# Two first loads moved to ScalarE's queue, and three small transfers made one

## What was changed

SyncE's queue now begins with x of group 0, then the gate's bias row. The constants and, behind them, the columns are issued at the start of ScalarE's program, on ScalarE's queue. The three transfers of one row each into `gate_three` are one transfer of three rows, and TensorE waits for 16 counts in place of 48. The lists of steps of the engines and all arithmetic are the same.

```diff
--- before.py
+++ after.py
@@ -363,10 +363,8 @@
                 sp.dma_start(past[:, part, :], past_d[h]).then_inc(past_loaded[h], 16)
 
 
-            sp.dma_start(cols_sb[:, :], cols_d).then_inc(cols_in, 16)
+            load_x(0)
             sp.dma_start(gate_row[:, :], gate_row_d).then_inc(gate_row_in, 16)
-            sp.dma_start(const[:, :, :], const_d).then_inc(const_in, 16)
-            load_x(0)
             load_past(0)
             load_past(1)
             sp.dma_start(win_raw, win_d).then_inc(win_in, 16)
@@ -374,8 +372,7 @@
             sp.dma_start(win_rows[:, :, :], win_rows_d).then_inc(win_rows_in, 16)
             sp.dma_start(gain_rows[:, :], gain_rows_d).then_inc(gain_rows_in, 16)
             sp.wait_ge(gate_row_split, 4)
-            for part in range(3):
-                sp.dma_start(gate_three[part:part + 1, :], gate_parts[:, part, :]).then_inc(gate_three_in, 16)
+            sp.dma_start(gate_three[:, :], gate_parts[:, :, :]).then_inc(gate_three_in, 16)
             load_x(1)
             sp.dma_start(wout_raw[:, :], wout_d).then_inc(wout_in, 16)
             sp.dma_start(coup[:, :], coup_d).then_inc(coup_in, 16)
@@ -605,7 +602,7 @@
                     for t in range(ST):
                         last = nc.tensor.matmul(ps_gate[:, t, :], xT[:, b, c, t * P:(t + 1) * P], wgate_raw[:, c, :],
                                                 start=(c == 0 and t == 0), stop=False, skip_group_check=True)
-                pe.wait_ge(gate_three_in, 48)
+                pe.wait_ge(gate_three_in, 16)
                 for t in range(ST):
                     last = nc.tensor.matmul(ps_gate[:, t, :], ones_three[:, :], gate_three[:, :], start=False, stop=True,
                                             skip_group_check=True)
@@ -770,6 +767,8 @@
                 return nc.scalar.activation(dst, src, ACT.Identity, scale=scale, bias=bias)
 
 
+            act.dma_start(const[:, :, :], const_d).then_inc(const_in, 16)
+            act.dma_start(cols_sb[:, :], cols_d).then_inc(cols_in, 16)
             act.wait_ge(pool_made, 6 + NCH)
             nc.scalar.activation(table_load, minus_half[:, 0:1], ACT.Silu)
```

## The program it belongs to

```python
h = layernorm(x)                                # plain, no gain
xn = layernorm(h) * n1_g + n1_b
beta = xn @ in_proj_w.T                         # real and imaginary part, 64 each
c[t] = a * exp(i*frequency) * c[t-1] + beta[t]  # a = sigmoid(log_decay); the reference does it by FFT
eig = couple(c)                                 # four 16x16 blocks
h1 = h + sigmoid(xn @ gate_w.T + gate_b) * (eig @ out_proj_w.T)
m = h1 + silu(layernorm(h1)*n2_g+n2_b @ mlp_w1.T + mlp_b1) @ mlp_w2.T + mlp_b2
x = x + layernorm(m)
y = layernorm(x); w1, w2 = dequantise(fc1_q, fc1_scales), dequantise(fc2_q, fc2_scales)
z = y + 0.5 * (silu((layernorm(y)*gamma+beta_) @ w1 + fc1_bias) @ w2 + fc2_bias)
out = x + layernorm(z)
```

## The kernel as it stood

| what | value |
|---|---|
| time, median of 3 runs | 151.62 us (151.53 to 151.74) |
| the profiled execution's own time | 151.5 us |
| its span on the slowest core (core 6) | 149.7 us |
| spans of the cores, 0 to 7 | 148.4, 148.7, 148.6, 148.6, 149.6, 148.5, 149.7, 148.5 us |
| granted clock of the cores, 0 to 7 | 0.993, 0.993, 0.992, 0.992, 0.980, 0.995, 0.983, 0.995 |
| TensorE busy | 139.6 us, 93% of the span |
| VectorE, ScalarE, GpSimd busy | 71%, 65%, 66% |
| chain that ended last | TensorE 71%, VectorE 21%, issue 2%, DMA 1% |
| granted clock on core 6 at 15 to 18 us | 0.50 (1.00 before 14 us and after 19 us) |

### One profiled run, no edit

The page is one execution under the profiler, slowest core; times in us unless marked ns, Lnnn a source line. Parts: engine busy times, 40 slices in busy tenths (PEclk is TensorE's granted clock), DMA queues, the critical chain, the costliest instruction groups (busy, mean ns, idle before and its releaser), DMA issues.

```text
span 149.7 us, 3045 instructions; the slowest of 8 cores (148.4 to 149.7 us)
## 1 busy us (share of the span) xinstructions
PE 139.6 (93%) x1077; PEld 131.0 (87%) x1077; DVE 106.1 (71%) x349; ACT 97.3 (65%) x206; POOL 98.6 (66%) x101
## 2 busy tenths in 40 slices
PE   7976998899999899999999999999999999999950
PEld 5866787688789699998999999999999999999950
DVE  3988975867999999999956507758757402948563
ACT  4195386643768593697599877696865369946820
POOL 5302968195048859998999998495756536955181
PEclk9999599999999999999999999999999999999997
DMA  3999970296000690000000000000000000200032
GB/s 13 326 290 315 314 267 10 70 245 250 2 0 0 201 346 20 2 0 4 0 0 0 4 0 0 0 4 0 2 2 4 0 0 0 73 1 0 0 114 96
DMA packets 3856, 11.15 MB, mean 74 GB/s; under 512 B 641, under 2 KB 1410, under 8 KB 3074
## 3 DMA queue, kind: packets, MB, share of 16 engines
q1 hardware_dynamic: 3698, 10.83, 23.1%
q10 hardware_dynamic: 144, 0.13, 0.3%
HBM read 9.91 MB, written 1.05 MB: 73 GB/s over the span
## 4 chain that ended last, share of the span: by engine, by line
PE 71%; DVE 21%; issue 2%; DMA 1%; POOL 1%; ACT 1%; DVEq 0%
PE ps_acc L539 9%; PE ps_acc L540 9%; PE ps_acc L541 9%; PE ps_hid L540 9%; PE ps_hid L539 9%; PE ps_hid L541 9%; PE ps_gate L606 3%; PE ps_T L571 3%; PE ps_hid L660 2%; PE ps_out L623 2%; DVE wup_raw L1289 2%; DVE scanned L1173 2%; PE ps_beta L593 1%; DVE turned_in L1156 1%; DMA cols_sb<-cols 1%
## 5 line engine op out<-in xcount | busy, mean ns | idle before, releaser
L512 POOL TENSOR_TENSOR hid_lo<-past,hid_hi 128x512 fp32r<-128x512 f32 x30 | 41.0, 1370 | 22.0 <-ACT hid_hi L770 21.5
L939 ACT ACTIVATE past<-ps_hid,cols_sb 128x256 f32<-128x256 f32 x62 | 25.8, 468 | 18.2 <-PE ps_hid L541 13.0
L770 ACT ACTIVATE hid_hi<-past 128x512 fp32r<-128x512 f32 x31 | 19.6, 633 | 1.0
L539 PE MATMUL ps_hid<-x1T_hi,wup_hi 128*128 128x256 f32 x64 | 18.7, 292 | 0.0
L539 PE MATMUL ps_acc<-wdown_hi,hid_hi 128*128 128x256 f32 x64 | 18.6, 291 | 0.0
L540 PE MATMUL ps_hid<-x1T_lo,wup_hi 128*128 128x256 f32 x64 | 18.1, 282 | 0.0
L541 PE MATMUL ps_hid<-x1T_hi,wup_lo 128*128 128x256 f32 x64 | 18.0, 282 | 0.0
L540 PE MATMUL ps_acc<-wdown_lo,hid_hi 128*128 128x256 f32 x64 | 18.0, 281 | 0.0
L541 PE MATMUL ps_acc<-wdown_hi,hid_lo 128*128 128x256 f32 x64 | 17.9, 280 | 0.0
L540 PE MATMUL ps_hid<-yT_lo,fup_hi 128*128 128x256 f32 x62 | 17.5, 283 | 0.0
L539 PE MATMUL ps_hid<-yT_hi,fup_hi 128*128 128x256 f32 x62 | 17.5, 282 | 0.0
(11 more groups left out here) (229 smaller groups left out, 395.3 us busy)
## 6 DMA issues: line engine op xcount, KB each, us to landing
scales<-s SPq DMA_DIRECT2D x2, 1024.0 KB, 10.2
x_in<-x_own SPq DMA_DIRECT2D x4, 256.0 KB, 6.4
past<-x_past SPq DMA_DIRECT2D x2, 512.0 KB, 6.4
wup_raw<-w SPq DMA_DIRECT2D x1, 1024.0 KB, 9.3
wdown_raw<-w SPq DMA_DIRECT2D x1, 1024.0 KB, 12.2
wup_raw<-q SPq DMA_DIRECT2D x1, 1024.0 KB, 8.5
wdown_raw<-q SPq DMA_DIRECT2D x1, 1024.0 KB, 7.7
out<-rows_g SPq DMA_DIRECT2D x3, 256.0 KB, 2.5
```

What stands on the lines that cost most here:

```text
L512: nc.gpsimd.tensor_tensor(low, plain, high.bitcast(F32), ALU.subtract).then_inc(low_done, 1)
L539: nc.tensor.matmul(dst, w_hi, a_hi, start=start, stop=False, **kw)
L770: return nc.scalar.activation(dst, src, ACT.Identity, scale=scale, bias=bias)
L939: last = nc.scalar.activation(plain[:, h, :], hidden(q, h), ACT.Silu, bias=bias[:, m:m + 1])
```

## Forecast, written ahead of the run

The chain of waits from the columns' landing through VectorE to TensorE was taken to bound the kernel: 151.62 + 1.0 (bounds 0.4 and 1.9) - 0 = 152.6 us, range 151.5 to 153.8.

## Measured

The edit cost 3.3% of the run time.

The changed kernel took 156.63 us (median of 4 runs, 155.85 to 157.53) against 151.63 us for the kernel before: slower, by a ratio of 1.0332 (95% interval 1.0275 to 1.0388). The profiled execution took 155.85 us (before 151.5 us), with spans of 152.4 to 154.0 us over the cores (before 148.4 to 149.7 us).

The account below looks back on a forecast made before the run.

Parts of the forecast that it names:

- Term 1: Columns behind the constants on ScalarE's queue: issue moves them about 0.4 us, queueing up to 1.9 us; middle 1.0 us later.
- Term 2: From VectorE's first operation on the columns: the 1.0 us passes whole to TensorE, nearly full from there, and the end.
- Term 3: TensorE's half-clock stretch at the eight gate products (3.26 us): longer idle may stretch it, up to about 1 us, not summed.
- What becomes earlier brings nothing: Earlier x, the gate's merged rows and later loads lie off the chain of waits; their gain in the sum is 0.
- An earlier x was to bring nothing: Statistics of x of group 0 start at 9.44 us behind their engine's own work; x landing 1.2 us earlier gains nothing.
- later loads were forecast to start 2 us sooner: Dropping two gate-row transfers starts later loads some 2 us sooner; no engine waits on those in the first 40 us.
- The forecast's way to a faster kernel: Half-clock stretch moves away and columns come only 0.4 us late: about 150.9 us; faster by over 0.2% had chance 0.14.

## Looking back

### Why the prediction was wrong

**The direction was right, the size was not.** 152.6 us was forecast, with 153.8 us as the upper end; 156.63 us was measured. The main cause is that the per-partition columns, which VectorE's first operation waits for, come 3.0 us later (5.60 against 2.56 us in the median), which starts TensorE's first useful product (the turning of x of group 0) 2.6 us later. The second cause is TensorE's clock: during or after the longer wait it stands at half for 6.8 us on seven cores, which adds 1.6 us on the slowest. In the profiled executions the two (2.7 and 1.6 us on that core) make up the 4.3 us between the slowest cores' spans; the last 0.7 us of the 5.0 us between the medians has no trace.

**Term 1, how late the columns come: forecast 1.0 us (0.4 to 1.9), measured 3.0 us.** This is the step that failed. The estimate took the constants' own landing of 3.6 us before the change as the worst that could stand ahead of the columns in ScalarE's queue. It left out that x of group 0, another 256 KB, now starts at the same moment on SyncE's queue, with the rest of that queue behind it. The constants themselves then took 4.4 us and the columns 4.5 us, and 0.77 to 0.96 MB had been moved by the time VectorE began, against 0.02 to 0.03 MB before. With the columns first on ScalarE's queue, x level with them and the constants 0.4 us behind, VectorE still began 1.7 us late; with the columns back first on SyncE's queue, the constants level with them and x 0.4 us behind, 1.8 us late; with all on SyncE's queue and only the constants ahead, 1.5 us late. With no large transfer before 1.1 us and the columns alone on ScalarE's queue it began at 2.74 us against 2.56 us. So in these runs the small transfer paid for each large one ahead of it or level with it, on whichever queue; here it had one of each, and later loads besides. The numbers fit the rule of the Trainium skill ("DMA: Bandwidth & Descriptors", "Queues, rings and completion order"), that a transfer's increment lands only after all earlier writes of the same DMA engine across its queues. Mere sharing of the engines would look alike, and no run parts them.

**Term 2, how much of that reaches the end: forecast all of it, measured nearly so.** The turning of x of group 0 came 2.6 us later for 3.0 us at the source, and the rest of the span after it was unchanged at equal clock (137.2 us before and after on cores with 3.4 us at half clock). There is no slack behind it. The 0.4 us came back ahead of it: VectorE's steps from the columns to the statistics of x took 6.49 us in place of 6.89 us on core 6.

**Term 3, the clock: left out of the sum as "up to about 1 us", measured 1.6 us on the slowest core and 2.4 to 3.0 us on five of the six cores that had no half clock before (1.1 us on the sixth).** The direction was foreseen and the size was not, partly because TensorE's wait grew by 2.0 us (2.03 to 4.05 us on the slowest core) and not by 1. This term was given no place in the sum, and is the second reason for the miss. The slowest core goes from 3.4 to 6.8 us at half clock; the rest of its span goes from 137.2 to 138.8 us. With 40 more products of no use in front of the turning of x, and the columns as late as ever, seven cores kept full clock and the kernel took 154.23 us in place of 156.63 us (1.0150 against 1.0332 times the kernel before). With 18 fewer in the kernel before, no transfer touched, all cores had 6.3 us or more at half clock and the time rose by a ratio of 1.0109 (1.0038 to 1.0179).

**What becomes earlier brings nothing: right in effect, wrong in one step.** An earlier x was to bring nothing, and its statistics indeed still start behind VectorE's own work. But later loads were forecast to start 2 us sooner, and the second group of x was issued at 8.55 us against 7.25 us: the gate's bias row of 1 KB, now behind x, reached GpSimd at 4.94 us in place of 2.56 us, and SyncE waits for what GpSimd makes of it. No engine waited on those loads, so this cost nothing.

**The forecast's way to a faster kernel** needed columns only 0.4 us late and a half-clock stretch that moves away. Neither came; the longer wait makes the clock worse, not better.

**What stays open.** Why ScalarE takes up one step 0.3 us later, near 40 us, in the two kernels that issue exactly one transfer at the start of its program (the constants, or the columns) is not settled. It occurs on all 8 cores of both, in none of the others, and not in the changed kernel, so it is no part of its 5.0 us. Nor is it known how much of the 3.0 us belongs to the loads behind x in SyncE's queue: no run held them back. It is also open what length of TensorE's wait brings the half clock: one core kept full clock after 2.54 us, another lost it after 1.47 us.

### What to carry to other kernels

A small transfer that the first operation waits for should be issued first, with no large one level with it: here a lead of 0.4 us over the first 256 KB, with the columns on ScalarE's queue and the large loads on SyncE's, left it 0.2 us late in the median (0.9 us on the latest core), while starting it level with one large transfer cost about 1.7 us and behind one and level with another 3.0 us. A second issuing queue saved issue time (0.4 us each), but the small load on it was not out of the way of the large one on the first. Where TensorE is kept busy by filler (products of no use) up to a wait, look at the latest arrival: the slip is paid a second time at half clock. The filler has a price too, as a core whose data came early was held back by it for 1.4 us.

### What the runs showed that was not expected

- The span is the start of the turning of x plus 135.9, 137.2 or 138.7 us, for 0, 3.4 or 6.8 us at half clock; this holds within 0.5 us on all cores of the kernel before, the changed kernel and the one with more products of no use. It is not a law of all kernels here: with the constants ahead of the columns, one core without half clock had 137.0 us and two with 6.8 us had 139.3 and 139.5 us.
- A start level with a large transfer on the other queue was no better than a place behind it on the same queue: VectorE's first operation on the columns began at 4.3 and 4.4 us against 4.05 us.
- With the constants alone on ScalarE's queue, an operation of VectorE that started 0.03 to 0.04 us behind one of GpSimd took 1.52 to 1.53 us in place of 0.42 us on six cores; on the other two, 0.03 us behind, it took 0.42 us and GpSimd's some 1.58 us. A slip of 0.3 us on a third engine, ScalarE, had brought the two that close.
